# Transposes of the identity on TensorE in eleven places of a two-stage graph transformer kernel

## The edit

```diff
+FILL = {
+    ("T1a", 0): 26, ("QK1", 0): 14, ("QK0", 1): 15, ("PV1", 0): 6, ("T2b", 0): 28, ("C01", -2): 23, ("OT0", -1): 20,
+    ("C00", -1): 17, ("HTb", -1): 45, ("N10", -1): 15, ("C10", -1): 11
+}
...
             def run(step, g):
                 p, n = g % 2, g // 2
                 wait_bank(pe, step, g)
+                for _ in range(FILL.get((step, g), FILL.get((step, g - NG), 0))):
+                    pe.transpose(bank(step)[:, 0:P], ident[:, :], ident[:, :])
                 if step in ("T1a", "T1b"):
                     for j in range(G):
                         pe.wait_ge(s_xn1[j], g + 1)
```

## The program it belongs to

```python
h = maximum(layernorm(x), 0)
q, k, v = h @ Wq.T, h @ Wk.T, h @ Wv.T + bv          # 12 heads of 32
scores = einsum('bqhd,bkhd->bhqk', q, k) * 384**-0.5 + 2 * adj
x = x + einsum('bhqk,bkhd->bqhd', softmax(scores), v) @ Wo.T + bo
h = maximum(layernorm(x), 0)
for l in range(2):
    u_left = h @ (h @ W_left[l].T).T / sqrt(384)
    u_right = h @ (h @ W_right[l].T).T / sqrt(384)
    u = u_left on the upper triangle and diagonal of adj, u_right below
    delta = exp(u) * adj
    ctx = (delta / delta.sum(2)) @ (h @ W_lin[l].T + b_lin[l])
    h = relu(layer_norm(ctx))
out = x + h
```

## Where the time went without the edit

| what | value |
|---|---|
| profiled execution, its own time | 1495.52 us |
| its span in the trace | 1493.4 us |
| TensorE busy (PE) | 1433.1 us, 96% |
| VectorE busy (DVE) | 1247.3 us, 84% |
| ScalarE busy (ACT) | 903.2 us, 60% |
| chain that ended last, share of TensorE | 89% |
| mean granted TensorE clock, 30 to 40 us | 0.66 |
| 60 to 70 us | 0.62 |
| 90 to 100 us | 1.00 |
| 1410 to 1420 us | 0.66 |
| 1450 to 1460 us | 0.67 |
| 1460 to 1470 us | 0.65 |

### One profiled run, no edit

One profiled execution on the slowest core, in us unless ns is written; L12 is line 12 of the kernel. 1 busy time (PEld: TensorE's weight loads), 2 busy tenths in 40 slices (PEclk: granted clock), 3 DMA queues, 4 the chain that ended last, 5 costly groups with the idle time before them and its releaser, 6 DMA issues.

```text
span 1493.4 us, 40282 instructions
## 1 busy us (share of the span) xinstructions
PE 1433.1 (96%) x14464; PEld 1396.6 (94%) x14464; DVE 1247.3 (84%) x4619; ACT 903.2 (60%) x2027; POOL 507.5 (34%) x921
## 2 busy tenths in 40 slices
PE   5799999999999999999999999999999999999884
PEld 4799999999999999999999999999999999999874
DVE  7688888888888888888888888888888888888863
ACT  7456666565666665666655666656566666566531
POOL 4113343323333323333423334332333342333322
PEclk9899999999999999999999999999999999999996
DMA  7313232213322223323122332222233222242200
GB/s 237 61 33 69 58 68 47 58 47 65 68 58 53 52 52 60 69 58 68 38 59 56 65 59 68 48 55 51 65 69 58 57 49 53 60 68 58 54 12 11
DMA packets 235682, 89.37 MB, mean 60 GB/s; under 512 B 206784, under 2 KB 235200, under 8 KB 235488
## 3 DMA queue, kind: packets, MB, share of 16 engines
q1 hardware_dynamic: 234912, 85.63, 27.2%
q0 software_dynamic: 576, 1.18, 0.2%
HBM read 23.86 MB, written 12.58 MB: 24 GB/s over the span
## 4 chain that ended last, share of the span: by engine, by line
PE 89%; DVE 3%; DMA 2%; ACT 2%; issue 1%; SPq 1%; POOL 1%; DVEq 0%; ACTq 0%; POOLq 0%
PE bank L468 77%; PE bank L474 4%; PE bank L541 4%; PE bank L529 2%; DMA pT<-prob_parts 2%; PE bank L548 1%; ACT prob L634 1%; SPq L453 1%; DVE prob_parts L827 0%; PE bank L560 0%; ACT prob_parts L644 0%; DVE work L856 0%; DVE work L859 0%; DVE weights L718 0%; DVE c_sb L752 0%
## 5 line engine op out<-in xcount | busy, mean ns | idle before, releaser
L468 PE MATMUL bank<-h,weights 128*128 128x256 f32 x3456 | 425.1, 280 | 3.9 <-DVE h L882 2.3
L468 PEld LDWEIGHTS bank<-h,weights 128*128 128x128 f32 x3456 | 412.5, 190 | 4.9 <-issue 4.9
L634 ACT ACTIVATE prob<-prob,rmin 128x128 f32<-128x128 f32 x768 | 243.9, 393 | 3.4 <-DVE rmin L793 3.4
L468 PE MATMUL bank<-weights,h 128*128 128x384 f32 x1152 | 228.2, 342 | 0.0
L468 PE MATMUL bank<-hA,weights 128*128 128x256 f32 x1728 | 219.6, 283 | 4.9 <-DVE rmin L793 2.7
L468 PEld LDWEIGHTS bank<-hA,weights 128*128 128x128 f32 x1728 | 212.2, 190 | 5.7 <-DVE rmin L793 3.1
L604 ACT ACTIVATE n<-bank 128x512 fp32r<-128x512 f32 x192 | 113.6, 593 | 145.0 <-PE bank L468 144.3
L468 PEld LDWEIGHTS bank<-weights,h 128*128 128x128 f32 x1152 | 194.2, 188 | 6.2
L932 POOL TENSOR_SCALAR less_mean_gnn<-mv_gnn 128x2 f32<-128x2 f32 x64 | 31.2, 487 | 423.2 <-DVE mv_gnn L710 423.2
L793 DVE CUSTOM_DVE_ANT_0 prob<-bank,adj_sb 128x128 f32<-128x128 f32 x768 | 171.6, 286 | 0.0
L705 DVE TENSOR_TENSOR n<-bank,n 128x512 fp32r<-128x512 f32 x192 | 128.8, 685 | 34.6 <-ACT n L604 29.8
(11 more groups left out here) (103 smaller groups left out, 2453.7 us busy)
## 6 DMA issues: line engine op xcount, KB each, us to landing
x_sb<-x SPq DMA_DIRECT2D x32, 384.0 KB, 3.2
out<-x SPq DMA_DIRECT2D x32, 384.0 KB, 2.7
adj_sb<-adj SPq DMA_DIRECT2D x32, 128.0 KB, 2.1
pT<-prob_parts SPq DMA_TRANSPOSE x256, 2.8
x<-w SPq DMA_DIRECT2D x3, 576.0 KB, 8.5
prob<-w SPq DMA_DIRECT2D x2, 576.0 KB, 4.7
prob_parts<-w SPq DMA_DIRECT2D x2, 576.0 KB, 5.7
pT<-w SPq DMA_DIRECT2D x2, 576.0 KB, 6.7
```

The lines of the kernel that those rows point to most:

```text
L468: mm = pe.matmul(out, lhsT, rhs, start=(n == 0), stop=(n == len(pairs) - 1))
L634: e = act.activation(prob[:, a * C + h // HC, :], prob[:, a * C + h // HC, :], ACT.Exp, bias=rmin[:, j, h:h + 1], scale=-1.0)
```

## A guess before measuring

TensorE was taken to bound the kernel (96% busy, 89% of the chain); the terms by place sum to -6.5 us, 0.4%, giving 1490.8 us, 8 times in 10 between 1485.5 and 1496.

## Measured

The kernel needs nearly the same time, 0.25% less.

The changed kernel took 1492.49 us, the median of 14 runs (1489.76 to 1494.08), against 1495.39 us for the kernel before on the same chips (14 runs, 1493.91 to 1497.61). The two medians differ by 2.9 us. The ratio over all these runs is 0.9975, with a 95% interval from 0.9967 to 0.9984: faster by 0.25%, which is 3.7 us of 1495.39. The profiled execution took 1493.96 us, with a span of 1492.0 us.

A forecast was written before the change was run, and what follows sets the result against it.

The forecast's parts named there:

- The mechanism, clock and nothing else: Whole kernel: the change adds no useful work and can only buy clock; a transpose costs some 0.11 us full, 0.25 half.
- T2b in the first group: Group 0, transposes and the row of matmuls behind: from 10.4 to about 7.3 us, of which -2.5 us counted.
- HTb and N10 in the last group: Last group, transposes and matmul row: from 9.7 to 7.2 us, less some 0.5 the second fill adds; -2.0 us.
- WO0 in the first group: First group, the step after PV1: from 3.12 us to about 1.8, counted as -1.3 us.
- QK0 in group 1: Group 1: 15 transposes start only when its bank is read, 3.3 us at half clock, half won back; +1.5 us.
- T1a and QK1: First rounds: up to -2.7 us on TensorE, but VectorE and ScalarE carry the chain at 28 to 34 us; -1 us.
- C01 and OT0: Last rounds, in 1410 to 1420 us, where the clock was 0.66: counted as -1.2 us.
- C00 and C10: Two further filled places: counted as 0 us.
- The way to slower: Identity transposes don't raise the clock, stay at 0.25 us, outrun nearly every gap: over 20 us added, about 1518 us; slower 0.07.

## Looking back

### Why the prediction was right or wrong

The main cause of the outcome: the kernel got 0.25% faster (1495.39 to 1492.49 us, ratio 0.9975) because the added transposes keep TensorE's clock at 2.4 GHz through part of the waits of the first and last rounds, and it got no faster because the largest of them stop too early, and two start too late, for the long rows of matmuls behind the waits. The 54 matmuls of N behind such a wait still took 7.99 and 7.61 us in the changed kernel. With the same idea carried up to those rows, where they then took 6.63 and 6.38 us, with the fill of QK0 left out and that of N10 moved to a bank already free, the kernel took 1487.08 us (ratio 0.9944), more than twice the gain.

The forecast was faster by 0.4%, 1490.8 us between 1485.5 and 1496. Direction and range held; the gain of 2.9 us by the medians, or 3.7 us by the ratio, was about half of the 6.5 us forecast. Step by step:

- **The mechanism, clock and nothing else: right.** After a filled wait the six transposes of T2 took 0.84 us instead of 1.52, those of HT 0.84 instead of 1.51, and the granted clock stood at 1.00 through the fill. The transposes of the identity also raise the clock from cold: at the start of the kernel 26 of them took 4.39 us, and the six real ones behind them 0.87 us instead of 1.51. The Trainium skill, in "TensorE: Matmul & The Clock Gate", section "What's actually happening", says that the default state is throttled and activity releases the throttle. The traces agree, since transposes whose result nobody reads were activity enough.
- **T2b in the first group (the wait before the transposes ahead of the first N), counted as -2.5 us: mis-sized.** From the first T2b transpose to the end of the N matmuls it took 11.7 and 10.6 us in the two traces without this fill (59.64 to 71.30 and 59.38 to 69.98) and 10.1, 9.9 and 10.1 us in the three with it: about -1.1 us. The forecast took N as running at full clock; it took 7.99 us, as two waits of 1.48 and 1.46 us lay between the fill and N and the clock was at 0.53 from 64 to 66 us.
- **HTb and N10 in the last group (the transposes between the graph layers and the row of N behind them), counted as -2.0 us: mis-sized by its rows.** From the first HTb transpose to the end of N it took 11.9 and 12.6 us in the two traces without these fills, 12.5 us with both, 12.3 us with HTb's alone and 13.2 us with N10's alone. So HTb's fill may have won back what N10's cost, and together nothing gained shows. Two things were missed: the clock fell again in the waits of 1.92 and 1.13 us before N, and N10's fill, priced at some 0.5 us, could begin only when its own bank had been read, ran at half clock and took 3.46 us: N began 1.9 us later than without it. With the fill long enough and N10's moved to a bank already free, the same stretch took 9.4 us, and the first group's 8.7 us: the forecast sizes of -2.0 and -2.5 us are what a closed gap gives.
- **WO0 in the first group, -1.3 us: right** by its rows, 3.12 to 1.84 us, and from PV1 to the first T2b transpose it took 12.9 us before and 11.6 us after. But it was 1.84 us in the kernel with fills at QK0 and N10 alone too, where the wait before PV1 was 0.84 instead of 1.86 us, so the place with six transposes isn't shown to be its cause.
- **QK0 in group 1 as a loss of 1.5 us: right.** Its 15 transposes took 3.46 us at half clock, and the 18 matmuls behind them fell from 3.68 to 2.72 us. From its bank's release to PV1 it took 12.3 to 12.7 us in the three traces without the fill and 13.8 to 14.0 us in the three with it. With only this fill and N10's, the kernel was 0.21% slower than before (interval 0.13% to 0.30%).
- **T1a and QK1, -1 us: about nothing.** The 54 QK matmuls fell from 8.43 to 6.59 us, but TensorE then waited 4.58 instead of 3.39 us for v_sum, and the start of QK0's stage lay at 34.0 and 33.8 us without the fills, at 32.8 to 34.7 us with them. VectorE and ScalarE carry the chain there, as forecast, and what is left, 0.4 us on the mean, is inside the scatter.
- **Not in the forecast: 0.8 us behind the first N.** From the end of that N to the start of N10 of group 0 it took 24.6 us in both traces without the fills of T1a, QK1, PV1 and T2b, and 23.8 us in all four with them. A wait of 0.65 us for pT before PV1 of group 1, which both of the former have, is gone.
- **C01 and OT0, -1.2 us:** their stretch, from the last PV0 to the start of N10 of group -2, took 15.7, 16.4 and 17.0 us in the traces without the fills and 15.1, 15.5 and 17.2 us with them. The mean is 0.4 us less, inside the scatter.
- **C00 and C10, 0: right.** From the start of N10 of group -2 to the first HTb transpose it took 35.6 to 35.8 us in all six traces, and from the end of the last N to the end of the kernel 21.8 to 21.9 us.
- **The way to slower,** fills that don't raise the clock and outrun the gaps: it did not happen where TensorE came in warm (28 transposes in 3.28 us). At the two places where it came in cold the fill did outrun its gap (15 in 3.46 us), and won back only part of that behind it.

Where the gain sits remains partly open, for the traces and the timed runs place it differently. By the rows above the first rounds gave some 2.1 us, where 3.3 us was forecast, and the last rounds about 0.4 us, where 3.2 us was forecast. By the timed runs it is the other way round: with the first rounds' fills alone the kernel took 1494.27 us, ratio 0.9997 (0.9988 to 1.0005), which gives the first rounds 0.4 us and, by the difference of the two ratios, leaves some 3.3 us to the last. A kernel on the same chip, with the fills of both ends but without those of QK0 and N10, took 1489.56 us, 4.7 us less than the one with the first rounds alone, and QK0's loss explains only 1.5 us of that. The granted clock of all executions points the same way: its mean over the span was 0.980 to 0.983 before, 0.980 to 0.985 with the first rounds' fills and 0.989 to 0.991 with all. That mean counts waits too, and its first 25 us can't be trusted (see below), so it is a hint and not a time. Which of the last rounds' fills brings the gain isn't shown: no kernel had them one by one, and the traces' scatter there is 2 us.

### What to carry to other kernels

A filler for the clock has to run up to the long row of matmuls that is to be fast; one that stops a microsecond or two before it, with small work between, saved here the 0.7 us of the small work and little of the row. It should write a bank that is already free when the wait begins: behind the wait for the step's own bank it started here at or near the time when the work itself could, at the low clock, and cost more than it won back. And for gains of a few microseconds a pair of traces can point to the wrong end of the kernel, so time the parts alone.

### What the runs showed of the hardware

- The granted clock fell although no single wait was long: around waits of 1.48 and 1.46 us with 0.84 us of transposes between, it was 1.00 from 56 to 62 us, 0.62 in the next 2 us and 0.53 in the 2 us after. With the same waits filled it stayed at 1.00 from 54 to 66 us.
- The same 54 matmuls after a wait took 7.6 to 9.3 us in the five traces that leave such waits open, and 6.4 to 6.6 us in the one with the gaps closed: behind the same waits of 4.69 and 1.46 us the row took 8.84 us in one trace and 7.79 us in another. The Trainium skill, in "TensorE: Matmul & The Clock Gate", section "What's actually happening", calls the number of cold matmuls run-variable, depending on the phase at kernel start. The traces agree that it varies; what it depends on no run here shows.
- Between 0 and 25 us the profile of the kernel before grants 1.00 throughout, yet the first six transposes took 1.51 us there, as in the last round at 0.50. In this stretch durations tell the clock, the granted figure doesn't.
